# Zeroing, scatters and the count groups of a graph adjacency moved to other places in the program

## What was changed

- GpSimd scatters 7 edge columns a tile in the fourth key/value pass, 2 a step in the query stage and 6 a tile in all ten tiles of `wo`, then the last one, and then loads the table.
- GpSimd no longer zeroes `adj`. VectorE does so, three tiles of it at a time, in `z` tiles 0 to 3.
- `z` tiles 0 to 3 have no groups. Tiles 4 to 9 have four pairs each. The chunks of `s` have six pairs each until the 64 pairs are done (chunk 6 has four, chunk 7 none).
- On VectorE a step loads both bucket addresses first. Then it makes the one-hots of half 0, adds half 0 of the pair two back, makes the one-hots of half 1, and adds half 1.
- The `z` loop is unrolled on all engines, so that its addresses are constants. The last conversion of weight batch 8 comes after the last add.

```diff
@@ -48,7 +48,9 @@
 PAIRS = ((E + BUCKETS * (GP - 1)) // GP + 1) // 2
 GROUPS = 2 * PAIRS
 SPP = GROUPS * TG
-Z_PAIRS = 3
+Z_FIRST = 4
+Z_PAIRS = 4
+S_PAIRS = 6
 ROWS = P * SPP
 EXPERTS = 8
 FF = 512
@@ -57,15 +59,14 @@
 MOE_GROUPS = TOP * N // (2 * P) + EXPERTS
 MOE_TILES = 2 * MOE_GROUPS
 PLACED = -(-E // P)
-KV_PLACED = 8 * T
-Q_PLACED = 3 * (T + 3)
-WO_PLACED = 6
-assert KV_PLACED + Q_PLACED + WO_PLACED * (T - 3) >= PLACED > KV_PLACED + Q_PLACED
+KV_PLACED = 7 * T
+Q_PLACED = 2 * (T + 3)
+WO_PLACED = 6 * T
 SW = 256.0
 SX = 16.0
 SS = 4096.0
 COLS = [(0, 512), (512, 512), (1024, N - 1024)]
-assert GROUPS <= P and Z_PAIRS * T < PAIRS
+assert GROUPS <= P and Z_PAIRS * (T - Z_FIRST) + S_PAIRS * KC >= PAIRS
 
 
 
@@ -337,7 +338,7 @@
 
         def self_pairs(o):
 
-            return Z_PAIRS * T + (PAIRS - Z_PAIRS * T) * o // KC
+            return min(PAIRS, Z_PAIRS * (T - Z_FIRST) + S_PAIRS * o)
 
         def q_loop(eng, body):
 
@@ -567,7 +568,6 @@
             pool.wait_ge(S["lnT_lo"], T)
             for j in range(2):
                 pool.dma_start(xin[:, j, :], x_t[:, j, :]).then_inc(S[f"xin_in{j}"], 16)
-            pool.memset(adj[:], 0.0).then_inc(S["zeros_made"], 1)
 
             def wo_body(c, j, conv):
 
@@ -577,12 +577,6 @@
 
             def wo_load(c, j):
                 pool.dma_start(xin[:, j, :], x_t[:, c, :]).then_inc(S[f"xin_in{j}"], 16)
-
-            def wo_place(c):
-
-                n = KV_PLACED + Q_PLACED + WO_PLACED * c
-                for k in range(n, min(n + WO_PLACED, PLACED)):
-                    place(k)
 
             def table_load():
 
@@ -595,10 +589,12 @@
                 wo_body(c, c % 2, None)
                 if c < T - 2:
                     wo_load(c + 2, c % 2)
-                if c < T - 3:
-                    wo_place(c)
-                if c == T - 3:
-                    table_load()
+                n = KV_PLACED + Q_PLACED + WO_PLACED // T * c
+                for k in range(n, n + WO_PLACED // T):
+                    place(k)
+            for k in range(KV_PLACED + Q_PLACED + WO_PLACED, PLACED):
+                place(k)
+            table_load()
 
 
             with pool.Fori(0, KC // 2) as i:
@@ -963,16 +959,14 @@
 
                     pe.wait_ge(S["z_lo"], c - 1)
                 b = 4 - 4 * j
-                q = 0
                 for pos in range(KC):
                     m = nodes_unit([b, b + 1], tile_of(act_hi, c), tile_of(act_lo, c), [0, 1], PLAIN, [pos])
                     if pos == KC - 1:
                         m.then_inc(S["zp_ready"], 1)
-                    if pos not in (2, 6):
-                        group(Z_PAIRS * c + q // 2, (j + q // 2) % 2, q % 2)
-                        q += 1
-
-            chunk_loop(pe, z_body)
+                    if c >= Z_FIRST:
+                        group(Z_PAIRS * (c - Z_FIRST) + pos // 2, pos // 2 % 2, pos % 2)
+
+            steps_of(pe, z_body)
 
             pe.wait_ge(S["w_lo"], 8 * 8)
             pe.wait_ge(S["wo_biased"], T)
@@ -1006,7 +1000,7 @@
                                           start=(k == 0 and n_pass == 0), stop=(k == KC - 1 and n_pass == 2))
                         if k == KC - 1 and n_pass == 2:
                             m.then_inc(S["s_ready"], 1)
-                        if 3 * KC * (g - first + 1) <= (3 * k + n_pass + 1) * (last - first):
+                        if g < last and KC * (g - first + 1) * 3 <= (3 * k + n_pass + 1) * 2 * S_PAIRS:
                             group(g // 2, g // 2 % 2, g % 2)
                             g += 1
                 assert g == last
@@ -1306,20 +1300,25 @@
                 act.activation(counts[:, par].rearrange("p a n -> p (a n)"), ps[:, 6 + par, :], ACT.Copy)                    .then_inc(S["grp_copied"], 1)
 
             def z_body(c, j, conv):
-                copy_pair(Z_PAIRS * c, j)
+                if c >= Z_FIRST:
+                    copy_pair(Z_PAIRS * (c - Z_FIRST), 0)
                 if conv is not None and j == 0:
                     convert(7, conv, False)
-                copy_pair(Z_PAIRS * c + 1, 1 - j)
+                if c >= Z_FIRST:
+                    copy_pair(Z_PAIRS * (c - Z_FIRST) + 1, 1)
+                    copy_pair(Z_PAIRS * (c - Z_FIRST) + 2, 0)
                 act.wait_ge(S["zp_ready"], c + 1)
                 settle(act)
                 act.activation(z_hi[:, ds(c, 1), :].rearrange("p a d -> p (a d)"), banks(4 - 4 * j, 2), ACT.Copy,
                                scale=1.0 / SW).then_inc(S["z_hi"], 1)
-                copy_pair(Z_PAIRS * c + 2, j)
-
-            chunk_loop(act, z_body)
+                if c >= Z_FIRST:
+                    copy_pair(Z_PAIRS * (c - Z_FIRST) + 3, 1)
+
+            steps_of(act, z_body)
 
             for o in range(KC):
-                for pair in range(self_pairs(o), self_pairs(o + 1) - 1):
+                full = self_pairs(o + 1) - self_pairs(o) == S_PAIRS
+                for pair in range(self_pairs(o), self_pairs(o + 1) - (1 if full else 0)):
                     copy_pair(pair, pair % 2)
                 act.wait_ge(S["s_ready"], o + 1)
                 if o > 1:
@@ -1328,7 +1327,8 @@
                 settle(act)
                 act.activation(s0[:, o % 2, :], banks(3 - 3 * (o % 2), 3, N), ACT.Identity, scale=1.0 / (SW * SX),
                                bias=colv[:, 0, o:o + 1]).then_inc(S["s_biased"], 1)
-                copy_pair(self_pairs(o + 1) - 1, (self_pairs(o + 1) - 1) % 2)
+                if full:
+                    copy_pair(self_pairs(o + 1) - 1, (self_pairs(o + 1) - 1) % 2)
                 if o % 2 == 0:
                     convert(8, o // 2, False)
 
@@ -1787,32 +1787,42 @@
                 wo_body(2 * i + 1, 1, i - 1)
 
 
-            dve.wait_ge(S["table_in"], 16)
-            dve.wait_ge(S["wo_x"], T)
-
-            def one_hots(pair, par):
+
+            adj_of = adj[:].rearrange("p t (d n) -> p (t d) n", n=CH)
+
+            def one_hots(pair, h):
+                par = pair % 2
+                if pair > 1:
+                    dve.wait_ge(S["grp_ready"], 2 * pair + h - 3)
+                for t in range(TG):
+                    at = 2 * TG * pair + TG * h + t
+                    dve.tensor_scalar(src_1h[:, 2 * par + h, t, :], iota_d[:, 0:P], edges[:, at:at + 1, 0], None,
+                                      ALU.is_equal)
+                    m = dve.tensor_scalar(dst_1h[:, 2 * par + h, t, :], iota_d[:], edges[:, at:at + 1, 1], None,
+                                          ALU.is_equal)
+                m.then_inc(S["onehot"], 1)
+
+            def buckets_of(pair):
+                return [dve.value_load(block_i[0:1, g:g + 1], min_val=0, max_val=BUCKETS - 1)
+                        for g in (2 * pair, 2 * pair + 1)]
+
+            def add_group(pair, h, b):
+                if h == 0:
+                    dve.wait_ge(S["grp_copied"], pair + 1)
+                if 2 * pair + h > 0:
+
+                    dve.wait_ge(S["grp_added"], 2 * pair + h)
+                row = adj_of[:, ds(b, 1), :].rearrange("p a n -> p (a n)")
+                dve.tensor_tensor(row, counts[:, pair % 2, h, :], row, ALU.add).then_inc(S["grp_added"], 1)
+
+            def pair_step(pair):
+
+                late = buckets_of(pair - 2) if pair > 1 else None
                 for h in range(2):
-                    if not (isinstance(pair, int) and pair < 2):
-                        dve.wait_ge(S["grp_ready"], 2 * pair + h - 3)
-                    for t in range(TG):
-                        at = ds(2 * TG * pair + TG * h + t, 1)
-                        dve.tensor_scalar(src_1h[:, 2 * par + h, t, :], iota_d[:, 0:P], edges[:, at, 0], None,
-                                          ALU.is_equal)
-                        m = dve.tensor_scalar(dst_1h[:, 2 * par + h, t, :], iota_d[:], edges[:, at, 1], None,
-                                              ALU.is_equal)
-                    m.then_inc(S["onehot"], 1)
-
-            adj_of = adj[:].rearrange("p t (d n) -> p (t d) n", n=CH)
-
-            def add_pair(pair, par):
-                dve.wait_ge(S["grp_copied"], pair + 1)
-                for h in range(2):
-                    if not (isinstance(pair, int) and pair == 0 and h == 0):
-
-                        dve.wait_ge(S["grp_added"], 2 * pair + h)
-                    b = dve.value_load(block_i[0:1, ds(2 * pair + h, 1)], min_val=0, max_val=BUCKETS - 1)
-                    row = adj_of[:, ds(b, 1), :].rearrange("p a n -> p (a n)")
-                    dve.tensor_tensor(row, counts[:, par, h, :], row, ALU.add).then_inc(S["grp_added"], 1)
+                    if pair < PAIRS:
+                        one_hots(pair, h)
+                    if pair > 1:
+                        add_group(pair - 2, h, late[h])
 
             def z_low(c, j):
                 dve.wait_ge(S["z_hi"], c + 1)
@@ -1821,32 +1831,34 @@
                     .then_inc(S["z_lo"], 1)
 
             def z_body(c, j, conv):
-                if isinstance(c, int) and c == 1:
```

(29 more changed lines are left out.)

## The computation

```python
xn = layernorm(x)
deg_inv = 1 / maximum(segment_sum(ones, dst), 1)
def sage(h, Ws, Wn, b):
    agg = segment_sum(h[src], dst)            # sum over the edges that end at a node
    return h @ Ws + (agg * deg_inv[:, None]) @ Wn + b
gnn = sage(relu(sage(xn, W_self0, W_neigh0, b0)), W_self1, W_neigh1, b1)
mix = layernorm(attention(xn, Wq, Wk, Wv)) @ Wo.T + bo   # q, two k and two v, states k^T v
x = x + gnn + mix
f = layernorm(x)
p, e = top_k(f @ router_w.T + router_b, 2)    # weights: softmax of p
y = sum(w_e * (gelu(f @ w1[e].T + b1[e]) @ w2[e].T + b2[e]))
out = x + layernorm(y + f)
```

## Where the time went without the edit

| | us |
|---|---|
| median of three runs | 1922.56 |
| the profiled execution: its own time | 1919.62 |
| the profiled execution: its span in the trace | 1918.1 |
| TensorE busy (share of the span) | 1734.7 (90%) |
| VectorE busy | 1096.9 (57%) |
| GpSimd busy | 500.0 (26%) |
| 735 to 865 us (`z`): TensorE, VectorE, ScalarE busy of 130.0 | 125.55, 89.75, 34.63 |
| 865 to 983 us (`s`): TensorE, VectorE, ScalarE busy of 118.0 | 113.24, 75.08, 37.19 |
| 554 to 690 us (the query stage and the start of `wo`): TensorE busy of 136.0 | 127.20 |
| first one-hot; first and last add to `adj`; first degree matmul (start times) | 743.64; 749.9, 982.7; 983.2 |
| starts of the low part of `z` tiles 0 to 3 on VectorE, 1.22 to 1.23 each | 757.65, 769.48, 782.55, 794.18 |
| GpSimd's zeroing of `adj`, one memset from 657.4 | 10.784 |
| two conversions of a weight block on VectorE (`convert`) | 2.35 |

### Its profile

One profiled execution on the slowest core, in us unless ns is written; L12 is line 12 of the kernel. 1 busy time (PEld: TensorE's weight loads), 2 busy tenths in 40 slices (PEclk: granted clock), 3 DMA queues, 4 the chain that ended last, 5 costly groups with the idle time before them and its releaser, 6 DMA issues. The chain is left out here.

```text
span 1918.1 us, 29575 instructions
## 1 busy us (share of the span) xinstructions
PE 1734.7 (90%) x10116; PEld 957.1 (50%) x10116; DVE 1096.9 (57%) x2063; ACT 595.2 (31%) x816; POOL 500.0 (26%) x512
## 2 busy tenths in 40 slices
PE   7999999999999999999989999999939999999800
PEld 3454444444455544555545544444437766667500
DVE  6767868654576335676653312344447667776365
ACT  4432323222265301333221111001025556555311
POOL 2221121278645572000000000222221111111066
PEclk9999999999999999999999999999959999999955
DMA  5210101201110144111221111133168888888554
GB/s 226 81 55 23 45 23 45 78 23 44 45 44 22 36 147 131 44 44 63 85 76 54 60 44 44 66 125 105 55 263 286 302 307 310 300 302 304 213 180 146
DMA packets 68619, 232.38 MB, mean 121 GB/s; under 512 B 12352, under 2 KB 12608, under 8 KB 68544
## 3 DMA queue, kind: packets, MB, share of 16 engines
q1 hardware_dynamic: 39600, 141.80, 20.9%
q0 software_dynamic: 28944, 89.59, 13.4%
HBM read 187.02 MB, written 44.34 MB: 121 GB/s over the span
## 5 line engine op out<-in xcount | busy, mean ns | idle before, releaser
L755 PE MATMUL ps<-wslot,act_hi 128*128 128x512 f16 x1280 | 487.4, 381 | 4.3 <-DVE wslot L1442 1.8
L756 PE MATMUL ps<-wslot,act_hi 128*128 128x512 f16 x1280 | 487.2, 381 | 0.0
L757 PE MATMUL ps<-wslot,act_lo 128*128 128x512 f16 x1280 | 487.1, 381 | 0.0
L757 PEld LDWEIGHTS ps<-wslot,act_lo 128*128 128x128 f16 (+1 forms) x1280 | 125.7, 98 | 152.4 <-issue 2.5
L755 PEld LDWEIGHTS ps<-wslot,act_hi 128*128 128x128 f16 (+1 forms) x1280 | 125.7, 98 | 143.8 <-issue 5.1
L756 PEld LDWEIGHTS ps<-wslot,act_hi 128*128 128x128 f16 (+1 forms) x1280 | 125.7, 98 | 138.6 <-issue 1.9
L2022 DVE SCALAR_TENSOR_TENSOR wslot<-stage,wslot 128x1024 f16<-128x1024 f32 x128 | 152.9, 1223 | 52.9 <-ACT wslot L1398 52.4
L524 POOL DMA_INDIRECT bucket_rows<-pay,idx x157 | 166.6, 1061 | 49.6 <-issue 45.0
L1146 PE MATMUL ps<-xT_hi,wslot 128*128 128x256 f16 x544 | 149.0, 274 | 0.0
L1147 PE MATMUL ps<-xT_lo,wslot 128*128 128x256 f16 x544 | 149.0, 274 | 0.0
L1148 PE MATMUL ps<-xT_hi,wslot 128*128 128x256 f16 x544 | 148.9, 274 | 0.0
(11 more groups left out here) (299 smaller groups left out, 2915.8 us busy)
## 6 DMA issues: line engine op xcount, KB each, us to landing
stage<-in_weights SPq DMA_DIRECT2D x208, 512.0 KB, 4.9
moe_rows<-yo POOLq DMA_DIRECT2D x34, 512.0 KB
b_bc<-in_b SPq DMA_DIRECT2D x17, 512.0 KB, 6.3
xin<-in_x SPq DMA_DIRECT2D x10, 512.0 KB, 5.9
xin<-in_x POOLq DMA_DIRECT2D x10, 512.0 KB, 4.8
mixed<-mo POOLq DMA_DIRECT2D x10, 512.0 KB, 5.1
xm<-mixed POOLq DMA_DIRECT2D x10, 512.0 KB, 4.4
y<-yb POOLq DMA_DIRECT2D x10, 512.0 KB, 4.2
```

Of the source, the lines that this page charges most:

```text
L755: pe.matmul(ps[:, b, :], lh, w_at(s, pos, 0, 0, 512), start=(pos == 0), stop=False)
L756: pe.matmul(ps[:, b, :], lh, w_at(s, pos, 1, 0, 512), start=False, stop=False)
L757: m = pe.matmul(ps[:, b, :], ll, w_at(s, pos, 0, 0, 512), start=False, stop=(pos == KC - 1))
```

## Expected

The prediction took TensorE to bound the kernel where the change acts, so only its waits could move: 4.5 + 4.9 + 2 - 3, some 8 us less. It forecast 1914.5 us, with a range of 1907 to 1922.

## Timing with the edit

Run time went down by 1.5%.

The changed kernel takes 1893.62 us (median of four runs, 1891.04 to 1896.07). The kernel before takes 1921.88 us on the same chip. The ratio is 0.9852, with a 95% interval of 0.9835 to 0.9869: about 28 us less, 3.5 times the 8 us that were forecast, and outside the range of 1907 to 1922.

The account below looks back on a forecast made before the run.

Parts of the forecast that it names:

- the first group: Start of the adjacency: starting groups at z tile 4 gives the table some 40 us more and should remove TensorE's 4.5 us wait.
- the degree sum: End of the adjacency: no groups in chunk 7 of s should remove TensorE's 4.9 us wait for the last additions.
- the waits in the query stage: Query stage: fewer scatters may give 2 us of TensorE's 5.9 us of waits there.
- waits for one-hots: Stage s: 40 pairs take VectorE about 102 us against 100 on TensorE, so about 3 us come back as waits.
- The adjacency's own terms: Stages z and s: waits of 4.5 and 4.9 us go, 3 us return; a pair takes VectorE 2.35 us.
- The other side: Stage s: exposed loads make TensorE wait 18 us, kernel about 1929 us; slower by over 0.2% had chance 0.10.
- The rival: Stage s: a pair takes 2.75 us, 40 pairs 118 us; slower by over 0.2% had chance 0.10.
- VectorE's pace: Stages z and s: VectorE needs an estimated 2.35 us a pair; TensorE offers one each 3.0 us in z, 2.5 in s.

## Review

### Why the prediction was wrong

The forecast was 8 us less. It took off the waits of TensorE for the first group (4.5 us) and for the degree sum (4.9 us), and 2 us of the waits in the query stage, and gave back 3 us as waits for one-hots. Measured are 28 us less, from 1921.9 to 1893.6 us.

**Main cause.** About half of the gain came from relieving GpSimd. In the kernel before, TensorE followed GpSimd in three places, and the forecast looked at one, the table at the end of GpSimd's queue, which held the first group. The other two:
- In the last key/value pass, eight scatters at 1.26 us and a late power of the norms made 12.0 us a tile, against 11.0 us of TensorE. TensorE waited 4.9 us there for the low part of k, and 3.5 us at the first transposes of q. Seven scatters let TensorE keep its pace, and both waits went.
- In the output projection, a memset of 10.8 us on GpSimd held back the stores that free VectorE's buffers. TensorE waited 3.3 us for them, and these waits went too.

The changed kernel with eight scatters put back took 1902.0 us (8.4 more). With the memset put back on GpSimd it took 1897.9 (4.3 more). With only the groups' schedule and VectorE's order changed, the kernel took 1908.1, which is 13.4 us less than before. The remaining 15 us of the 28, good to some 4 us, thus come from what GpSimd was relieved of.

**The steps that failed.** The first is a term put at nothing. Only the scatters of the query stage, where they fell from three to two a step, were given a value. The step from eight to seven in the key/value pass and the move of the zeroing were given none, and no reason. Of 29.5 us of waits that TensorE has from the last key/value pass to the product with `adj` in the trace before, the forecast named 15.3; those for k, for the normalised q and for the projection's buffers, 11.7 us, were not among them, and they all went. The 2 us of the query stage were taken from the wrong waits: those for the low part of q are 6.2 us after the change, 5.9 before. The pass could have been computed from the trace before. It has scatters 1.26 us apart, a power of 1.9 us, and 11.0 us a tile in the earlier passes: 8 x 1.26 + 1.9 = 12.0 is over 11.0, 7 x 1.26 + 1.9 = 10.7 is under it.

The second is the price of a wait. Each was taken at its length, but in the trace before the wait of the first group and that of the degree sum were each followed by some 3 us at the lower clock (granted 0.50 and 0.53). The thirty matmuls of the degree sum took 7.09 us so, and 5.41 in the changed kernel, at a granted clock of 1.00. That is 1.7 us on top of a wait. From the last key/value pass to the product with `adj` the changed kernel is 26.8 us shorter, 19.0 in idle time of TensorE and 7.8 in the busy time of the same matmuls.

**The parts need each other.** Seven scatters alone, in the kernel before, with the ten left over moved to the output projection, gave only 1.5 us (1919.5 us). The pass ran at 11.0 us a tile, but the first group then waited 10.2 us instead of 4.5, because GpSimd's queue up to the table ended no earlier. With groups from `z` tile 4 on, TensorE no longer waits for the table: the first one-hot is at 758.54 us, 35 us after `z` began, and no wait stands there.

**The adjacency's own terms.** This mechanism was right. The waits of 4.5 and 4.9 us did go, and 1.9 us of waits for one-hots came, where 3 had been forecast. A pair took VectorE 2.44 us (2.35 forecast). Yet the groups' part alone measured 13.4 us, where its terms gave 6.4. Its trace has four slow stretches fewer, an estimate of 6.7 us. Two of them followed the two waits. The other two followed waits that the groups' part does not touch; that they went is not shown to be its doing.

**The other side.** The rival was that the address loads stay exposed, a pair takes 2.75 us, and TensorE waits 18 us. With the two additions together again, a pair took 2.69 us, TensorE waited 10.2 us for one-hots, and the kernel took 1905.9 us, 12.3 more than the changed one. So the tighter schedule does depend on the order of VectorE's work; the changed order provides it.

**The range** of 1907 to 1922 was drawn around VectorE's pace alone, which turned out to be the well-known part.

**What stays open.** The query stage's share was not run by itself. The first transposes of q waited 3.5 us with eight scatters a tile and three a step (2.2 in a second such kernel), 0.5 with eight and two, 0.5 with seven and three, and not at all with seven and two. So either step takes most of this wait away, and their gains do not add up. Why some waits are followed by the lower clock and others of the same length are not stays open too.

### What to carry to other kernels

Before pricing an item that moves on an idle-looking engine, add up that engine's work in one step of the loop and compare it with the step of the engine that bounds: GpSimd was busy 26% of the span and still 1 us too slow in each of eight tiles. List all waits of the bounding engine wherever the change touches another engine, not only those at the place that the change is about. A gain upstream is kept only if the next thing that both wait for comes earlier too, or is needed later. Price a wait of TensorE with the slow stretch that may follow it, 1.7 us here.

### What the runs showed of the hardware

- A scatter of 128 rows issued by GpSimd takes 0.96 us with 0.30 us of idle time before it, 1.26 us in all, when scatters follow each other. The Trainium skill, Perfetto Trace Analysis, What "DMA-bound" means, says that a solid track of DMA slices on the issuing engine is the generation of descriptors, not the movement of data, and can be the bound by itself. This case agrees in so far as the 16 DMA engines were busy 15% of the time from 430 to 480 us in the trace before, GpSimd 80%, and the pace was GpSimd's.
- Waits of equal length were not always followed by the lower clock. A wait of 2.4 us for the low part of q stands at the same place in all seven traces. Over the 3 us after it the granted clock was 0.50 in three of them (the kernel before and the changed one among them), 0.62 in one and 1.00 in three. After a wait of 2.09 us in `wo` it was 0.64 over the next 4.6 us in the kernel before, and 1.00 over 3 us in the changed kernel with the memset on GpSimd. The Trainium skill, TensorE: Matmul & The Clock Gate, Part 1, says that in the kernels measured there the clock took two levels only, and that the number of slow matmuls varies from run to run of one kernel. The first agrees: matmuls of 512 columns took 0.38 or 0.63 us, with a few between at the ends of a stretch. The second is not shown here, where each kernel has one trace.
- The thirty matmuls of the degree sum took 7.09 us in the two traces in which TensorE had waited 4.9 us for them, with about 3 us of them at the lower clock, and 5.41 us in the other five.
- A wait for the addition before and an address load, between two dependent additions, leave VectorE idle for 0.76 us. With both loads ahead of the pair, 0.50 us stands idle before the next one-hot and nothing between the additions.
